# First edge sum of a graph layer: the adder of a block's rows, the queue that moves them, and the place of a group's transposes

## The diff under test

- The DMA that adds `win` to memory goes. SyncE now loads the 128 rows of `sum0` into `so_far`, VectorE adds them to the PSUM bank into `win`, and SyncE stores `win`; the load waits until the store of the block before has landed.
- ScalarE no longer moves the bank, and GpSimd only gathers. `win` is one buffer instead of two.
- SyncE's stores, loads and clears of a group stand at steps 1, 3, 4 and 5 of the expert loop. Extra blocks come in step 3 (`BEFORE` 5 to 4), and the next group's sums are added in and normed one step earlier.
- TensorE transposes the next group's rows ahead of the last `up2`, and the last `down` of a group follows the first edge block of the next group. The gates get a copy in two buffers (one more small VectorE operation per group), since the last `down` is scaled when the next gates are already there.

```diff
-BEFORE = 5
+BEFORE = 4
...
-def gather_and_add(pool, nc, P, T, S, index, rows, win, table, sums, index_set, rows_in, rows_used, win_out, added):
+def gather_rows(pool, nc, P, T, S, index, rows, table, index_set, rows_in, rows_used):
...
-        apart(pool, win_out, q + 1, S["started"])
-        apart(pool, added, q * 16, S["started"])
-        pool.dma_start(sums[bass.ds(row, WIN), :], half_of(win, q), accum_op=ALU.add).then_inc(added, 16)
...
-            if h == 0 and (not first or b > 1):
-                add_last(b - 2, b - 2)
-        add_several(b, pool.snap(windows * b), b - 1 if not first or b > 0 else None)
...
-def move_windows(act, nc, q_reg, windows, bank, win, rows_used, win_out, added, started):
...
-        nc.scalar.activation(half_of(win, q), bank, ACT.Copy).then_inc(win_out, 1)
+def add_to_rows(sp, T, S, P, b, q_reg, windows, sums, so_far, win, loaded, win_out, stored):
+    with sp.Fori(0, windows) as w:
+        q = sp.snap(q_reg)
+        nodes = sums[bass.ds(window_row(sp, T, P, b, w), WIN), :]
+        apart(sp, stored, q * 16 + 16, S["started"])
+        sp.dma_start(so_far[:, :], nodes).then_inc(loaded, 16)
+        apart(sp, win_out, q + 1, S["started"])
+        sp.dma_start(nodes, win[:, :]).then_inc(stored, 16)
+        sp.reg_add(q_reg, q_reg, 1)
...
+def take_window(dve, nc, q_reg, bank, so_far, win, rows_used, loaded, win_out):
+    q = dve.snap(q_reg)
+    dve.wait_ge(rows_used, q * CH + 3 * CH)
+    dve.wait_ge(loaded, q * 16 + 16)
+    nc.vector.tensor_tensor(win[:, :], bank, so_far[:, :], ALU.add).then_inc(win_out, 1)
+    dve.reg_add(q_reg, q_reg, 1)
...
 @block.sync
+                def group(g, first, final):
+                    begin, middle, end = edge_plan(sp, T, g)
+                    for e in range(E0):
+                        edges_of_step(sp, e, begin, middle, end, NB, sum_block)
+                        if e == 1 and not first:
+                            store_x2(g - 1)
+                        if e == 3 and not first:
+                            store_xl(g - 1)
+                        if e == 4 and not final:
+                            load(g + 1)
+                        if e == 5 and not first:
+                            zero_sums(g - 1)
...
-                with sp.Fori(1, G - 1) as g:
-                    store_normed(g - 1)
-                    load(g + 1)
-                    zero_sums(g - 1)
...
 @block.tensor
                         if e > 0:
                             down(g, e - 1)
+                        elif not first:
+                            down(g - 1, E0 - 1)
+                        if e == E0 - 1 and not final:
+                            transpose_xn(g + 1, g * (2 * KD * E0) + 2 * KD * e)
                         up2(g, e)
                         if e == 0:
                             transpose_gates(g)
-                    if not final:
-                        transpose_xn(g + 1)
-                    down(g, E0 - 1)
...
 @block.scalar
-                        edges_of_step(act, e, begin, middle, end, NB, sum_block)
...
+                        elif e == E0 - 1 and not final:
+                            take_xnT(g + 1)
                         take_h(g, e, 1)
...
-                    if not final:
-                        take_xnT(g + 1)
...
 @block.vector
                         rest_of_h(g, e, 0)
+                        finish_step(e, begin, middle, end)
                         if e == 0:
                             gates(g)
+                            if not first:
+                                add_y(g - 1, E0 - 1)
...
                         if e + 1 < E0:
-                            edges_of_step(dve, e + 1, begin, middle, end, NB, sum_block)
+                            at_step(e + 1, begin, end, begin_block)
+                        elif not final:
+                            rest_of_x(g + 1)
+                            pick_first(g + 1)
                         rest_of_h(g, e, 1)
-                        if e == E0 - 2 and not final:
+                        if e == E0 - 3 and not final:
                             add_sums(g + 1)
                             norm_first(g + 1, 0)
-                    if not final:
-                        rest_of_x(g + 1)
-                        pick_first(g + 1)
-                    add_y(g, E0 - 1)
```

More of the change, by code:

```diff
@@ L701, in gather_and_add @@
     turn_of = index.shape[1]
-    def add_window(b, w, q):
-        row = window_row(pool, T, P, b, w)
-        apart(pool, win_out, q + 1, S["started"])
-        apart(pool, added, q * 16, S["started"])
-        pool.dma_start(sums[bass.ds(row, WIN), :], half_of(win, q), accum_op=ALU.add).then_inc(added, 16)
[L711 to L728, removed]
     def gather(turn, r):
@@ L751, in gather_and_add @@
             gather(turn, r)
[L752 to L757, removed]
 def multiply_windows(pe, nc, b, q_reg, windows, bank, sel, rows, rows_in, rows_used, sel_done, win_out):
@@ L775, in multiply_windows @@
         pe.reg_add(q_reg, q_reg, 1)
-def move_windows(act, nc, q_reg, windows, bank, win, rows_used, win_out, added, started):
[L780 to L786, removed]
-        nc.scalar.activation(half_of(win, q), bank, ACT.Copy).then_inc(win_out, 1)
-        act.reg_add(q_reg, q_reg, 1)
+def add_to_rows(sp, T, S, P, b, q_reg, windows, sums, so_far, win, loaded, win_out, stored):
[7 more added lines that the diff above has]
+        sp.reg_add(q_reg, q_reg, 1)
 def first_index(nc, T, index, index_set):
@@ L794, in first_index, with next_index @@
         nc.vector.tensor_copy(index[:, b, :], T["src"][:, b * CH:(b + 1) * CH]).then_inc(index_set, 1)
-def pick_windows(dve, nc, b, q_reg, windows, T, index, index_set, at_base, sel, rows_used, base_set, sel_done, weight=None):
-    half = CH // 2
+def next_index(dve, nc, b, q_reg, T, index, index_set, rows_used):
     following = dve.alloc_register()
@@ L807, in pick_windows @@
     nc.vector.tensor_copy(index[:, bass.ds((b + 2) % index.shape[1], 1), :].rearrange("p a j -> p (a j)"), column_of(T["src"], following * CH, CH)).then_inc(index_set, 1)
[L808 to L827, removed]
@@ new lines, in pick_window @@
+def pick_window(dve, nc, b, w, q_reg, T, at_base, sel, rows_used, base_set, sel_done):
+    half = CH // 2
+    q = dve.snap(q_reg)
+    dve.wait_ge(sel_done, q * 2)
+    nc.vector.tensor_scalar(at_base[:, :], T["iota"][:, :], column_of(T["base"], b), column_of(T["offset"], w), ALU.add, ALU.add).then_inc(base_set, 1)
+    for h in range(2):
+        if h == 0:
+            dve.wait_ge(base_set, q + 1)
+        dve.wait_ge(rows_used, q * CH + (CH + (h + 1) * half))
+        nc.vector.tensor_tensor(sel[:, h * half:(h + 1) * half, :], at_base[:, :].unsqueeze(1).to_broadcast([128, half, WIN]),
+                                column_of(T["dst"], b * CH + h * half, half).unsqueeze(2).to_broadcast([128, half, WIN]), ALU.is_equal).then_inc(sel_done, 1)
@@ L844, in dense_layer @@
         sel = sb("b_sel", [128, CH, WIN], F32R)
-        win = sb("b_win", [128, 2, D + 1])
+        win = sb("b_win", [128, D + 1])
+        so_far = sb("b_so_far", [128, D + 1])
         w1, w2, wo = W["W1"], W["W2"], W["Wo"]
@@ L868, in dense_layer @@
         gate = sb("b_gate", [SUB, PER, E0])
+        gate_of = sb("b_gate_of_group", [SUB, 2, PER, E0])
         gateT = sb("b_gateT", [E0, PER, SUB])
@@ L873, in dense_layer @@
         h_full = [sb(f"b_h{i + 1}_full", [128, KD, GRP]) for i in range(2)]
-        xnT = h_full[1]
+        xnT = h_full[0]
         h1 = [sb(f"b_h1_part{i}", [128, KD, GRP], F32R) for i in range(2)]
@@ L896, in dense_layer @@
         win_out = sem("b_win_out")
-        added = sem("b_added")
+        loaded = sem("b_so_far_in")
+        stored = sem("b_win_stored")
         fold = sem("b_fold")
@@ L953, in _, with sum_block @@
                 windows = windows_of(sp, T, P)
+                q = window_counter(sp, "b_sp_window")
+                def sum_block(b):
+                    add_to_rows(sp, T, S, P, b, q, windows, M["sum0"], so_far, win, loaded, win_out, stored)
                 def load(g):
                     need = sp.value_load(T["need"][0:1, bass.ds(g, 1)] if not isinstance(g, int) else T["need"][0:1, g:g + 1], min_val=1, max_val=NB)
-                    apart(sp, added, need * windows * 16, S["started"])
+                    apart(sp, stored, need * windows * 16 + 16, S["started"])
                     if not isinstance(g, int) or g > 0:
@@ L964, in load, with store_x2 @@
                         sp.dma_start(sums[low:high, :, :], group_rows(M["sum0"], g)[low:high]).then_inc(sums_in, 16)
-                    for low, high in PARTS:
                         sp.dma_start(half(acc, g)[low:high], group_rows(M["xs"], g)[low:high]).then_inc(sums_in, 16)
-                def store_normed(g):
+                def store_x2(g):
                     apart(sp, y_done, g * (USES * PER) + (USES * PER + PER), S["started"])
@@ L971, in store_normed, with store_xl @@
```

(118 more changed lines are left out.)

## The program it belongs to

```python
def _L0_gnn_ref(feat, W_self, W_neigh, src, dst):
    h_self = feat @ W_self
    h_neigh = feat @ W_neigh
    h_sparse = _maxk(h_neigh, MAXK)
    msg = h_sparse[src]
    summed = jax.ops.segment_sum(msg, dst, num_segments=n)
    deg = jax.ops.segment_sum(jnp.ones((src.shape[0],)), dst, num_segments=n)
    neigh = summed / jnp.maximum(deg, 1.0)[:, None]
    return h_self + neigh

def _L0_ffn_ref(x, Wr, br, W1, ..., Wo, bo):
    feat = jnp.mean(x, axis=0)
    w = jax.nn.softmax(feat @ Wr + br, axis=-1)
    h = jnp.einsum('bfd,edh->bfeh', x, W1) + b1
    h = jax.nn.relu(_bn(h, g1, be1, m1, v1))
    h = jnp.einsum('bfeh,ehk->bfek', h, W2) + b2
    h = jax.nn.relu(_bn(h, g2, be2, m2, v2))
    y = jnp.einsum('bfeh,ehd->bfed', h, Wo) + bo
    return jnp.einsum('bfed,fe->bfd', y, w)

x = x + _L0_gnn_ref(_layernorm(x), L0_gnn_W_self, L0_gnn_W_neigh, src, dst)
x = x + _L0_ffn_ref(_layernorm(x)[None], L0_ffn_Wr, ...)[0]
```

## Baseline

| | before |
|---|---|
| median of 3 runs | 6148.06 us (6140.01 to 6159.56) |
| the profiled execution, its own time | 6143.36 us |
| its span | 6141.9 us |
| granted TensorE clock, mean | 0.865 |
| busy: TensorE / VectorE / ScalarE / GpSimd | 77% / 51% / 34% / 68% |
| L740, a gather on GpSimd | x1664, 1015 ns |
| L773 and L774, the products of the edge sum | x1664 each, 452.4 and 439.6 us busy |
| L1576, an add of 256 columns from PSUM on VectorE in the second sum | x208, 425 ns |
| GpSimd's software queue | 723.13 MB, 43.7% of 16 engines |
| SyncE's queue | 257.22 MB, 13.7% |

### Its profile

The page is one execution under the profiler, slowest core; times in us unless marked ns, Lnnn a source line. Parts: engine busy times, 40 slices in busy tenths (PEclk is TensorE's granted clock), DMA queues, the critical chain, the costliest instruction groups (busy, mean ns, idle before and its releaser), DMA issues. The chain is left out here.

```text
span 6141.9 us, 112946 instructions
## 1 busy us (share of the span) xinstructions
PE 4734.5 (77%) x24380; PEld 3888.4 (63%) x24381; DVE 3144.4 (51%) x8505; ACT 2082.3 (34%) x3753; POOL 4157.8 (68%) x4332
## 2 busy tenths in 40 slices
PE   7754889898989998998956665666666666758998
PEld 3334778787878887887744444444444444648998
DVE  8862556565656656565532333333333333446765
ACT  4431445454545554555510000000000000446665
POOL 5566777777777777777347777777777777164554
PEclk8876899999999999999987878888888788559999
DMA  5556777777777777777435555555555555773211
GB/s 174 171 160 174 200 208 207 213 203 211 207 210 212 204 206 208 208 206 209 120 124 151 158 156 145 159 157 157 156 157 152 151 158 154 222 209 111 70 58 38
DMA packets 444389, 1037.53 MB, mean 169 GB/s; under 512 B 91621, under 2 KB 228750, under 8 KB 441080
## 3 DMA queue, kind: packets, MB, share of 16 engines
q0 software_dynamic: 265344, 723.13, 43.7%
q1 hardware_dynamic: 159353, 257.22, 13.7%
q10 hardware_dynamic: 19508, 55.45, 2.8%
HBM read 824.94 MB, written 212.77 MB: 169 GB/s over the span
## 5 line engine op out<-in xcount | busy, mean ns | idle before, releaser
L740 POOL DMA_INDIRECT b_rows<-kept_rows,b_index x1664 | 1689.7, 1015 | 649.7 <-issue 434.5
L1472 POOL DMA_INDIRECT c_rows<-x_normed,c_index x1664 | 1579.8, 949 | 640.5 <-issue 475.2
L1499 PE MATMUL c_sum_ps<-c_rows,c_sel 128*128 128x256 f32 x3328 | 1112.5, 499 | 765.7 <-DMA c_rows<-x_normed,c_index 561.7
L1499 PEld LDWEIGHTS c_sum_ps<-c_rows,c_sel 128*128 128x128 f32 x3328 | 797.8, 249 | 1084.8 <-issue 521.2
L1165 ACT ACTIVATE b_h_part<-b_h_ps,b_shift,b_g 128x500 fp32r<-128x500 f32 x800 | 613.9, 767 | 902.9 <-PE b_h_ps L1024 902.6
L1303 DVE TENSOR_TENSOR b_h_part<-b_h_full,b_h_part 128x500 fp32r<-128x500 f32 x800 | 531.3, 679 | 451.0 <-ACT b_h_full L1165 342.0
L1056 PE MATMUL b_y_ps<-first_of_Wo,b_h_part 128*128 128x256 f32 x3200 | 656.4, 297 | 51.3 <-DVE b_h_part L1303 30.4
L1544 ACT ACTIVATE c_sums_columns<-c_t_ps 128x500 f32<-128x500 f32 x50 | 27.7, 586 | 1885.9 <-PE c_t_ps L1509 1885.7
L1576 DVE TENSOR_TENSOR c_win<-c_sum_ps,c_so_far 128x256 f32<-128x256 f32 x208 | 88.4, 425 | 1079.2 <-PE c_sum_ps L1499 932.4
L773 PE MATMUL b_sum_ps<-b_rows,b_sel 128*128 x1664 | 452.4, 305 | 227.5 <-DMA b_rows<-kept_rows,b_index 217.6
L1165 ACT ACTIVATE b_h_full<-b_h_ps,b_shift,b_g 128x500 f32<-128x500 f32 x800 | 613.0, 766 | 0.0
(11 more groups left out here) (257 smaller groups left out, 8259.2 us busy)
## 6 DMA issues: line engine op xcount, KB each, us to landing
sum<-b_win POOLq DMA_DIRECT2D x208, 128.5 KB
b_rows<-kept_rows,b_index POOLq DMA_INDIRECT x1664
c_rows<-x_normed,c_index POOLq DMA_INDIRECT x1664, 2.8
c_so_far<-sum SPq DMA_DIRECT2D x208, 128.0 KB, 2.2
sum<-c_win SPq DMA_DIRECT2D x208, 128.0 KB
kept_rows<-a_kept_parts SPq DMA_DIRECT2D x25, 896.0 KB
expert_rows<-c_zeros ACTq DMA_DIRECT2D x32, 520.0 KB
f_w<-in_L_ffn_w POOLq DMA_DIRECT2D x16, 1024.0 KB, 7.9
```

Source lines behind the costliest of these rows:

```text
L740: nc.gpsimd.indirect_dma_start(out=rows[:, r % 2, j, 0:2 * D].bitcast(F32), out_offset=None, in_=table, in_offset=bass.IndirectOffsetOnAxi ...
L1472: nc.gpsimd.indirect_dma_start(out=rows[:, r, j, :], out_offset=None, in_=M["xl"], in_offset=bass.IndirectOffsetOnAxis(ap=index[:, r, j:j ...
L1499: nc.tensor.matmul(sum_ps[:, r % 2, 0:D], sel[:, r % 2, j, :], rows[:, r, j, :], start=j == 0, stop=j == CH - 1).then_inc(rows_used, 1)
```

## On the chip

New time over old: 0.9758, so faster.

| | before | after |
|---|---|---|
| median | 6145.24 us | 5998.43 us (5995.3 to 6002.77) |
| ratio, 95% interval | | 0.9758 [0.9739, 0.9777] |
| span of the profiled execution | 6141.9 us | 5994.0 us |
| mean granted clock | 0.865 | 0.872 |
| start of the first group's gate logits | 577.99 us | 562.83 us |

The gain lies in the edge sum under the dense layer. Of the 148 us between the two spans, 15 us are in the blocks ahead of the first group, 129 us (5.4 us each) in the 24 group periods up to the last group's logits, and 4 us behind.

What follows compares the result with a forecast made beforehand. TensorE was taken as 91% busy under the dense layer, about 9 us of each group idle. Savings of 2.8, 2.7 and 1.5 make 7.0 us a group, 175 over 25: 6148 - 175 = 5973 us, between 5905 and 6070.

Steps and rivals of the forecast that it cites:

- GpSimd's add goes, and two thirds (2.8) of the waits for gathered rows with it: Edge sum under the dense layer: without GpSimd's 1.03 us add per block, row waits fall by 2.8 us a group.
- 2.7 of the 3.3 at the border go: At a group's border, transposes and last down product get other products before them: 2.7 of 3.3 us waits a group go.
- The three named waits: TensorE's waits before the last part of a group's first second product, the transposes and last down product: 3.3 us a group.
- 1.5 comes back from the low clock: TensorE in the groups: fewer gaps mean less time at the low clock, estimated at 1.5 us a group.
- VectorE is only 62% busy, and its load, issued a step ahead, should be there: VectorE gains an add of about 0.42 us per block; its load is there in time; no cost counted.
- Load, add and store in a chain cost some 5 us in all at extra blocks: At extra blocks that follow each other, the chain of load, add and store costs some 5 us.
- The first blocks, paced by GpSimd, give 5 us in all: The first blocks, paced by GpSimd, give back as much as the extra blocks cost, some 5 us.
- The way to the other side, VectorE late in every block because the DMA engines are crowded: VectorE, waiting for its load, holds up TensorE 1.5 us in each of 208 blocks: 6285 us; slower had chance 0.06.

## Afterwards

### Why the prediction was right in its direction and near in size, and which step missed

The change took the DMA that adds a block's sums to memory off GpSimd, gave the add to VectorE and the row traffic to SyncE, and gave the border of a node group on TensorE (its end, with the next group's transposes and the last `down` product) other work to fill its waits. Forecast were 5973 us (a gain of 175 us), measured 5998 (a gain of 147, ratio 0.9758 [0.9739, 0.9777]).

The main cause of the gain: TensorE's group of 500 nodes fell from 101.4 to 96.0 us, because GpSimd no longer spends 1.03 us per edge block on the add and because the three waits at a group's border are gone. Both were tested. With only the old path of the sum back (ScalarE and the adding DMA on GpSimd) the kernel took 6091.2 us, 93 more. With only TensorE's old order back it took 6114.7 us, 116 more. That GpSimd's time is the main thing in the path rests on a third run: with a memset of 1.03 us per block put on GpSimd it took 6104.7 us, 106 more. The memset also made VectorE slower (64.0 to 66.1 us busy a group), so its 106 us are not GpSimd's time alone.

Point by point, in us per group where nothing else is said:

- **GpSimd's add goes, and two thirds (2.8) of the waits for gathered rows with it: near.** They fell from 4.6 to 2.0, and 0.9 of these 2.0 stand at extra blocks, where TensorE idles 3.6 us whichever operand comes last.
- **2.7 of the 3.3 at the border go: more than that went.** The three named waits went in full (3.2), and with them 0.6 of smaller ones, before the first products and the transposed gates: 3.8 in all.
- **1.5 comes back from the low clock: near.** TensorE's busy time fell by 1.2 (91.9 to 90.8 after rounding) at the same work, and the mean granted clock of the 20 periods rose from 0.96 to 0.98. The prediction gave no working for its 1.5, so that it came near is in part luck.
- **VectorE is only 62% busy, and its load, issued a step ahead, should be there: this step missed.** The load is not a step ahead: it is issued when the store of the block before has landed, 4.3 us after that store's issue in the median, which leaves it little room. Once in each group it also stood in SyncE's queue behind 1 MB of loads. VectorE waited for it over 3 us 24 times in 20 periods, 19 times there, and TensorE's wait for the `sel` matrix that VectorE builds next rose from 0.3 to 1.5. The add also stands ahead of VectorE's first addition of step 1, whose result TensorE waits for: that wait was 0.7, is 1.4, and was gone in a kernel with the new order and the old adder. Together 1.8 were lost where nothing was put. With the bulk load issued behind the small one the kernel took 5966.1 us, 32 less, and TensorE's wait for `sel` was 0.4.
- **Load, add and store in a chain cost some 5 us in all at extra blocks: no such cost shows.** TensorE idled 3.6 us at each of the six extra blocks of the 20 periods, and 5.0 before.
- **The first blocks, paced by GpSimd, give 5 us in all: they gave 15.** With the old path of the sum put back all 15 were lost, with the memset 7. So all of it is the new path, about half of it could be GpSimd's time, and the rest was not separated.
- **The way to the other side, VectorE late in every block because the DMA engines are crowded: it came in small.** Their share was 0.80, and what was lost is the 1.8 a group just named, not 1.5 in each of 8.3 blocks.

Rows, border and busy time less VectorE's cost make 2.5 + 3.8 + 1.2 - 1.8 = 5.7 a group against 5.4 measured. The total came as near as it did because errors offset each other: the cost on VectorE that was put at nothing (1.8 a group) stands against 1.1 more at the border and 10 us more in the first blocks.

The prediction also added the two halves as if each were worth its own sum. They are not. Against 6148.0 us of the kernel before, the new path of the sum alone (old order) gave 33 us, and the new order alone (old path) 57, together 90, where both give 147; even the far ends of the intervals, 48 and 77, do not reach the 137 at the near end of the whole. The first blocks do add up, and so does TensorE's idle time: the halves took 1.3 and 3.0 us from a group and the whole 4.3. The busy time doesn't: it rose by 0.3 in each half and fell by 1.2 in the whole.

What makes the busy time rise stays open. Low clock behind gaps is a part of it. With the old order back, a 2.33 us gap stood at each border, and in 8 of 20 groups the `down` product behind it ran at a granted clock of about 0.64 and took 4.4 to 4.6 us instead of 3.1; that is 0.6 us a group of the 1.4 by which busy time rose against the whole change. With the old path GpSimd had hardly any slack, waiting 15.6 us for TensorE in 1900 against 106.4 with the whole change; rows were waited for 5.2 us a group, and the mean granted clock of the 20 periods was 0.95 instead of 0.98. But neither measure ranks the kernels. Gaps of TensorE of 2 us or more came 29 times in 20 periods with either half (92.2 us busy a group), 21 times before (91.9), 18 times with the memset (92.5) and 14 times with both halves (90.8). The mean clock is 0.98 with the whole change and also with the old order back. How much of a rise is the clock and how much are short stalls that count as busy was not separated.

### What to carry to other kernels

Where two resources are nearly even (here GpSimd's 96 us and TensorE's 101 per group), don't measure the gains of two changes singly and add them: test the pair. A gap on TensorE can cost more than its length, as the products behind it may run at the low clock; count in how many places they do, since one place that is slow does not stand for all. When a small transfer is put on another engine's queue, look at what that queue issues just ahead of it, not only at how long before its use it is issued. And when work is added to an engine as a test, look whether it slows a neighbour.

### What the runs showed of the hardware that was not expected

- The same gap did not always bring the low clock. With TensorE's old order back, a gap of 2.32 to 2.34 us behind short transposes stood in all 20 groups. In 8 of them the product behind it took 4.4 to 4.6 us, in 12 it took 3.1. In one of the 8, looked at closely, the spacing of the matmuls doubled (0.12 to 0.215 us) only about 1 us after work had resumed. Behind the 1.1 us gaps at the same place of the kernel before it was 8 of 20 as well.
- A 128.5 KB load landed 9.3 us after its issue behind 1 MB in its queue, and at most 5.95 us after it ahead of that 1 MB, with the DMA engines 80% busy in both kernels. Over 20 groups of the changed kernel, the 19 such loads behind the 1 MB that VectorE waited for took 7.8 to 10.5 us, and the others that it waited for 2.9 to 5.4.
- A load and a plain store of the rows were no dearer for the DMA engines than the adding transfer. At nearly the same pace (98.7 and 99.2 us a group) the kernel with the adding transfer had a DMA share of 0.79, and the one with load and store (and a memset on GpSimd) 0.77.
- A memset of 1.03 us per block on GpSimd made some of VectorE's operations longer and left others alone: the mean of a 128x128 add went from 355 to 499 ns, while the 128x512 comparison that builds `sel` stayed at 690 and the 128x257 add from PSUM at 425.
